# Key halves of an attention layer: a new order on all engines, the block sums on VectorE, bias additions moved to the first halves

## What was changed

In the first halves VectorE makes a pair's block sums after the first tile's scores are evicted, instead of ahead of them, and from the third pair on the row term ahead of the evictions. GpSimd there adds the bias to the tile of x (`xs_bias`) and stores the sum to `xbo`, which the second halves load in place of x. In the second halves VectorE makes the block sums too, GpSimd's residual additions wait for the last of them, its additions of O come one pair later, and the load of the first half's O moves accordingly. On ScalarE the copy of O stands between the two exponentials of the second tile (`row_sums` and `probs`, formerly one function); on VectorE the quantization comes behind the last score eviction, and `ffn_out` is split from its statistics, `norm2`. The maximum of a tile is taken in one instruction instead of two. A few feed-forward products at the end of a second half use other PSUM banks (`ffn_bank`), the following projection starts earlier, and the second half's x is loaded from the input and no longer from a bf16 copy (`xbh`), which is gone.

```diff
-    xbh = scratch("xbh", [B * 4 * 128, 8 * TBW], BF16)
     o1h = scratch("o1h", [B * S, D], F32)
+    xbo = scratch("xbo", [B * S, D], F32)
...
+        def ffn_bank(F, t):
+            if t == 1 and F % NP == NP - 3:
+                return 0
+            return 4 if t == 1 and F % NP >= NP - 2 else 6
+
         def ps_wait(e, E_, k):
-            if E_ // NP % 2 == 0:
-                e.wait_ge(ps_dv, 4 * (h0_pairs(E_) - 1) + k)
-            else:
-                e.wait_ge(ps_po, 4 * h1_index(E_) + k)
+            e.wait_ge(ps_dv, 4 * E_ + k)
...
-                        e.wait_ge(y_dv, 20 * (ph + 1))
                 for j in range(4):
+                    if p == 0 and t == 0 and j > 0:
+                        e.wait_ge(y_dv, 20 * ph + (17, 19, 18)[j - 1])
...
             def ffn(F, t):
-                I = 2 * h1_index(F) + t
+                I, bank = 2 * h1_index(F) + t, ffn_bank(F, t)
                 e.wait_ge(aqt_ld[t], 16 * (h1_index(F) + 1))
                 if I == 0:
                     e.wait_ge(wq_dv, 8)
+                elif F % NP == NP - 3 and t == 1:
+                    e.wait_ge(s_ev, 4 * (F + 3))
+                elif F % NP == NP - 2 and t == 1:
+                    e.wait_ge(o_dv, 5 * (F + 2))
+                    e.wait_ge(o_ac, 2 * (F + 2))
+                elif F % NP >= NP - 2:
+                    e.wait_ge(f_ev, I - 1)
                 else:
                     e.wait_ge(f_ev, I)
                 for h in range(2):
                     for c in range(8):
-                        mm = e.matmul(ps[:, 6 + h, :], aqT[t][:, c, :],
+                        mm = e.matmul(ps[:, bank + h, :], aqT[t][:, c, :],
...
-                e.wait_ge(vt_dv, 4 * (ph + 1))
+                e.wait_ge(vt_dv, 4 * ph + 2)
...
                     attend(L)
+                    if b + 1 < B:
+                        proj_q(b + 1, 0)
                     ffn(L - 1, 0)
                     ffn(L - 1, 1)
-                    if b + 1 < B:
-                        proj_q(b + 1, 0)
                     ffn(L, 0)
                     ffn(L, 1)
...
+            def vt_sum(ph, i):
+                if i == 0:
+                    e.wait_ge(v_ev, 16 * (ph + 1))
+                    e.wait_ge(y_ac, 8 * (ph + 1))
+                    e.wait_ge(y_dv, 20 * (ph + 1))
+                    e.tensor_tensor(out=TV1, in0=V12, in1=V11, op=SUB).then_inc(vt_dv, 1)
+                elif i == 1:
+                    e.wait_ge(vt_dv, 4 * ph + 1)
+                    e.tensor_tensor(out=TV2, in0=V22, in1=TV1, op=SUB).then_inc(vt_dv, 1)
+                elif i == 2:
+                    e.wait_ge(vt_dv, 4 * ph + 1)
+                    e.tensor_tensor(out=TV3, in0=V22, in1=V12, op=SUB).then_inc(vt_dv, 1)
+                else:
+                    e.wait_ge(vt_dv, 4 * ph + 2)
+                    e.tensor_tensor(out=TV4, in0=V21, in1=TV2, op=SUB).then_inc(vt_dv, 1)
...
-                step(e.tensor_reduce(out=col(smx(t, 2)), in_=col(smx(t, 0), 2),
-                                     axis=AX, op=MAXO))
-                e.wait_ge(v_step, steps[0])
-                step(e.tensor_scalar(out=col(smx(t, 3)), in0=col(smx(t, 2)),
-                                     scalar1=col(rtc(i)), scalar2=None, op0=ADD))
+                step(e.tensor_scalar(out=col(smx(t, 3)), in0=col(smx(t, 0)),
+                                     scalar1=col(smx(t, 1)), scalar2=col(rtc(i)),
+                                     op0=MAXO, op1=ADD))
                 e.wait_ge(v_step, steps[0])
...
+            def norm2(F, t):
+                I = 2 * h1_index(F) + t
+                X = XR[F % 3]
                 e.wait_ge(f_ev, I + 1)
...
                         if hf == 0:
-                            if p >= 1:
-                                p_sums(G - 1)
-                            row_term(G, 0)
+                            if p >= 2:
+                                row_term(G, 0)
                             scores_out(G, 0, 0)
+                            if p < 2:
+                                row_term(G, 0)
                             scores_out(G, 0, 1)
                             neg_max(G, 0)
-                            if p == 0:
-                                vt_sums2(ph)
-                            row_term(G, 1)
+                            if p == 0 and ph == 0:
+                                w_quant(6)
+                            elif p == 0:
+                                vt_sum(ph, 0)
+                            elif p == 1:
+                                vt_sum(ph, 1)
+                            else:
+                                p_sums(G - 1)
+                            if p >= 2:
+                                row_term(G, 1)
                             scores_out(G, 1, 0)
+                            if p < 2:
+                                row_term(G, 1)
                             scores_out(G, 1, 1)
                             neg_max(G, 1)
+                            if p == 0 and ph == 0:
+                                w_quant(7)
+                                vt_sum(ph, 0)
+                            elif p == 1:
+                                p_sums(G - 1)
+                                vt_sum(ph, 2)
                             if p >= 1:
-                                for k in range(5):
+                                attend_out(G - 1, 0)
+                                attend_out(G - 1, 1)
+                            if p == 1:
+                                vt_sum(ph, 3)
+                            if p >= 1:
+                                for k in range(2, 5):
                                     attend_out(G - 1, k)
                         else:
                             scores_out(G, 0, 0)
@@ -1028,62 +1072,91 @@
                                 norm1(G - 2, 0)
                             scores_out(G, 0, 1)
                             neg_max(G, 0)
-                            if p == 0:
-                                vt_sums2(ph)
+                            if p <= 1:
+                                vt_sum(ph, 2 * p)
                             if p >= 2:
+                                p_sums(G - 1)
                                 a_scale(G - 2, 0)
                             if p >= 3:
                                 ffn_out(G - 3, 0)
+                                norm2(G - 3, 0)
                             scores_out(G, 1, 0)
                             if p >= 2:
                                 norm1(G - 2, 1)
+                            scores_out(G, 1, 1)
+                            if p == 1:
+                                p_sums(G - 1)
+                            neg_max(G, 1)
+                            if p == 0:
+                                vt_sum(ph, 1)
+                            elif p == 1:
+                                vt_sum(ph, 3)
+                            if p == 2:
+                                for k in range(4):
+                                    attend_out(G - 1, k)
                                 quant(G - 2, 0)
-                            scores_out(G, 1, 1)
-                            neg_max(G, 1)
+                                a_scale(G - 2, 1)
+                                attend_out(G - 1, 4)
+                                quant(G - 2, 1)
+                                continue
                             if p >= 2:
+                                quant(G - 2, 0)
                                 a_scale(G - 2, 1)
+                            if p >= 1:
+                                attend_out(G - 1, 0)
                             if p >= 3:
                                 ffn_out(G - 3, 1)
                             if p >= 1:
-                                attend_out(G - 1, 0)
+                                attend_out(G - 1, 1)
+                            if p >= 3:
+                                norm2(G - 3, 1)
+                            if p >= 1:
+                                attend_out(G - 1, 2)
                             if p >= 2:
                                 quant(G - 2, 1)
                             if p >= 1:
-                                for k in range(1, 5):
-                                    attend_out(G - 1, k)
+                                attend_out(G - 1, 3)
+                                attend_out(G - 1, 4)
...
-            def softmax(G, t):
-                i, hf = 2 * (G % NP) + t, G // NP % 2
+                elif n == 11:
...
+
+            def probs(G, t):
+                i, hf = 2 * (G % NP) + t, G // NP % 2
                 if hf == 1:
...
                     for G in range(G0, G0 + NP):
                         p = G - G0
                         if hf == 0:
-                            softmax(G, 0)
+                            row_sums(G, 0)
+                            probs(G, 0)
                             if p >= 1:
                                 attend_out(G - 1, 0)
-                            softmax(G, 1)
```

(167 more changed lines are left out.)

133 lines of the change are left out of this document (56 added, 77 removed).

## The program it belongs to

```python
# x: (16, 4096, 1024) f32, all weights 1024 x 1024
def attn(x):
    Q = x @ W1 + b1; K = x @ W2 + b2; V = x @ W3 + b3
    a = softmax(einsum('bse,bte->bst', Q, K) / 32)
    return einsum('bst,bte->bse', a, V) @ W4 + b4
def ffn(x):
    w_scale = mean(abs(weight)) + 1e-8
    wq = clip(round(weight / w_scale), -1, 1)
    a_scale = max(abs(x), axis=-1) + 1e-8
    aq = round(clip(x / a_scale * 127, -128, 127))
    return einsum('bsi,oi->bso', aq, wq) * (w_scale * a_scale / 127)
x = layernorm(x + attn(x))
out = layernorm(x + ffn(x))
```

## Where the time went without the edit

| | before |
|---|---|
| median time, us | 2976.61 |
| profiled execution, us | 2983.39 |
| its span on the slowest core, us | 2981.8 |
| TensorE matmul busy | 2556.5 us (86%) |
| VectorE busy | 1632.0 us (55%) |
| ScalarE busy | 1203.5 us (40%) |
| GpSimd busy | 906.4 us (30%) |
| granted TensorE clock, cores 0 to 7 | 0.933, 0.937, 0.933, 0.929, 0.922, 0.925, 0.912, 0.910 |

### One profiled run, no edit

How to read it: one execution, slowest core, us unless ns; L and a number is a source line. 1 busy time by engine, 2 the same in 40 slices (tenths; PEclk the granted TensorE clock), 3 DMA queues, 4 the chain that set the end, 5 groups by cost and what they waited for, 6 DMA issues and landing times.

```text
span 2981.8 us, 36715 instructions; the slowest of 8 cores (2936.8 to 2981.8 us)
## 1 busy us (share of the span) xinstructions
PE 2556.5 (86%) x10954; PEld 1100.8 (37%) x10954; DVE 1632.0 (55%) x2838; ACT 1203.5 (40%) x1867; POOL 906.4 (30%) x586
## 2 busy tenths in 40 slices
PE   7788899998978887988669989999999798898875
PEld 3333343443433333333224433444433333333332
DVE  2636545454446666666546534454435456766665
ACT  0132333333255555555422232423223455555563
POOL 2000000000065556655610000000002655665553
PEclk9999999999989999999889978998889788999998
DMA  9943455546134554455594254444442454445543
GB/s 172 206 158 96 110 123 130 121 128 170 48 85 107 141 142 107 115 132 134 128 160 158 68 100 122 118 130 117 113 124 53 96 135 124 121 110 141 142 104 87
DMA packets 437026, 363.67 MB, mean 122 GB/s; under 512 B 345056, under 2 KB 379872, under 8 KB 434272
## 3 DMA queue, kind: packets, MB, share of 16 engines
q1 hardware_dynamic: 377200, 191.43, 27.3%
q0 software_dynamic: 59488, 167.79, 22.6%
q10 hardware_dynamic: 144, 2.10, 0.2%
HBM read 206.06 MB, written 96.47 MB: 101 GB/s over the span
## 4 chain that ended last, share of the span: by engine, by line
PE 41%; DVE 21%; DMA 15%; issue 11%; ACT 6%; SPq 3%; POOL 1%; DVEq 1%; another core or an unknown queue 0%; ACTq 0%; POOLq 0%
PE ps L498 15%; PE ps L474 11%; DMA xr<-o1h 5%; PE ps L305 4%; DMA PT<-Pb 4%; PE ps L387 4%; PE ps L400 3%; DMA out<-xr 3%; DVE xr L954 2%; DVE stats L920 2%; DVE scor L833 2%; DVE zq L938 2%; DMA aqT<-aqb 2%; SPq L1589 2%; DVE junk L842 1%
## 5 line engine op out<-in xcount | busy, mean ns | idle before, releaser
L474 PE MATMUL ps<-xc,qtt 128*128 128x512 bf16 x4096 | 966.4, 397 | 106.9 <-DVE scor L833 80.0
L474 PEld LDWEIGHTS ps<-xc,qtt 128*128 128x128 bf16 x4096 | 412.5, 101 | 647.5 <-issue 280.9
L1185 ACT ACTIVATE Pb<-scor,stats 128x2048 bf16<-128x2048 f32 x128 | 255.8, 1999 | 691.1 <-DVE stats L859 524.7
L833 DVE TENSOR_SCALAR_CACHE_REDUCE scor<-ps 128x1024 f32<-128x1024 f32 x256 | 310.3, 1223 | 257.6 <-PE ps L474 256.9
L498 PE MATMUL ps<-VP,PT 128*128 128x512 bf16 x1024 | 297.4, 443 | 147.7 <-ACT O L1214 140.9
L1409 POOL DMA_DIRECT2D xs<-xt x128 | 72.2, 564 | 764.7 <-DVE junk L842 681.1
L498 PE MATMUL ps<-VTm,PS 128*128 128x512 bf16 x1024 | 253.3, 400 | 43.2 <-DVE scor L833 34.6
L488 PE MATMUL ps<-wqT,aqT 128*128 128x512 fp8e4 x1024 | 244.7, 395 | 48.1 <-DVE xr L954 29.3
L1204 ACT ACTIVATE Pb<-scor,stats 128x2048 bf16<-128x2048 f32 x128 | 256.3, 2002 | 12.1 <-ACT stats L1201 0.4
L498 PE MATMUL ps<-VP,PS 128*128 128x512 bf16 x1024 | 255.4, 406 | 5.9 <-DVE O L885 5.1
L1401 POOL DMA_DIRECT2D qtt<-qts x64 | 58.4, 912 | 588.6 <-DVE VP L801 227.4
(11 more groups left out here) (173 smaller groups left out, 3111.1 us busy)
## 6 DMA issues: line engine op xcount, KB each, us to landing
xs<-xt POOLq DMA_DIRECT2D x128, 512.0 KB, 4.3
qtt<-qts POOLq DMA_DIRECT2D x64, 512.0 KB, 5.9
o1h<-O SPq DMA_DIRECT2D x32, 1024.0 KB, 4.4
xr<-o1h POOLq DMA_DIRECT2D x32, 1024.0 KB, 6.5
out<-xr SPq DMA_DIRECT2D x64, 512.0 KB, 3.4
qts<-VP SPq DMA_DIRECT2D x32, 512.0 KB, 3.5
x<-xf POOLq DMA_DIRECT2D x8, 1024.0 KB, 27.4
xc<-xf POOLq DMA_DIRECT2D x8, 1024.0 KB, 56.8
```

The lines of the kernel that those rows point to most:

```text
L474: mm = e.matmul(ps[:, j, :], qtt[(G + 1) % 2][:, c, t * 128:(t + 1) * 128], XC[j][:, c, :], start=(c == 0), stop=(c == 7))
L833: e.tensor_scalar(out=scor[:, t, jp * 1024:(jp + 1) * 1024], in0=ps[:, 2 * jp:2 * jp + 2, :], scalar1=1.0, scalar2=NEG_BIG, op0=MUL, op1=MAXO,
L1185: e.activation(out=Pb[:, t, :], in_=scor[:, t, :], func=AF.Exp, scale=INV32, bias=col(smx(t, 4)), accum_out=col(smx(t, 5))).then_inc(e1_ac, 1)
```

## Forecast, written ahead of the run

The prediction took TensorE to set the pace inside the key halves, losing time only to short stalls and half-clock matmuls behind them. Savings of 192, 86 and 20 us gave 2977 - 298, about 2680 us, range 2590 to 2800.

## On the chip

The kernel now needs 13.3% less time.

The kernel after takes 2581.91 us, the median of 4 runs; the ratio to the kernel before is 0.8667 (0.8631 to 0.8702). Some executions had the cores of one die at a lower clock; ratios and traces are of undisturbed cores, but for the kernel before, whose core 7, shown here, ran one first half (1720 to 2220 us) at a granted clock of 0.85. The forecast was 2680 us, so the gain is about 100 us larger than said, and the time lies 8 us under the low end of the range.

The account below looks back on a forecast made before the run.

Parts of the forecast that it names:

- 192 us in the second halves: Second halves: each pair falls from 41.97 to 36 us, which over 32 pairs saves 192 us.
- 86 in the first: First halves: block sums and row term moved behind the eviction each pair waits 2.2 us for; 2.7 x 32 = 86 us won.
- the rebuilt ends: Rebuilt ends, together with the dropped copy of x: may give 20 us.
- a pair at 36 us: Second halves: TensorE needs 33 us a pair and took 41.97; not all is won, so 36 us.
- VectorE at 28 us a pair: Second halves: VectorE, busy 28 us a pair before, stays near 28 with the sums and less contention.
- The mechanism that was named: Second halves: of 9 us missing a pair, 5.4 wait for O's copy; the rest is late score eviction and slow matmuls.
- less contention with GpSimd: Second halves: quantization lasted 3.37 us while GpSimd added; GpSimd loses four 2.13 us block sums and two bias additions a pair.
- the named waits: Second halves: TensorE's 5.4 us wait for ScalarE's copy of O, and a late last score eviction behind a 3.37 us quantization.
- the prediction's stall: Second halves: TensorE waits 5.4 us a pair for ScalarE's copy of O, behind the second exponential and logarithm.
- an engine nearly idle: First halves: the bias additions and stores that come in land on a GpSimd nearly idle there.
- The strongest way to the other side: VectorE at 31 of 33 us delays second-half evictions; first-half stores and reloads delay row terms 3 us a pair: about 2990 us.

## Looking back

### Why the prediction was right in direction and too small

The main cause of the gain is the new order of the engines' lists in the second halves, above all that ScalarE no longer waits for the load of the first half's O at the head of its list. With the new order, but the block sums and the bias additions of the second halves kept on GpSimd, the two second halves took 1246.8 us instead of 1473.6: 227 of the 283 us that the whole change saves there. The whole kernel took 2618.35 us (ratio 0.8828), which also holds what the moved block sums save in the first halves; the smaller changes, such as a tile's maximum in one instruction and the other PSUM banks at the end, were in that run too and were not tried alone. The work taken off GpSimd without the new order shortened the second halves by 13 us, less than the cores of the kernel before differ among themselves (1466.1 to 1491.0). With only the scaling of the loaded O put back at the head of ScalarE's list, the kernel took 2789.23 us, ratio 0.9362 instead of 0.8667: over half of the gain is lost.

**The sum.** The forecast was 192 us in the second halves, 86 in the first and 20 for the rebuilt ends and the dropped copy of x, in all 2680 us. The traces show 283, 99 and 22 (the start of the run). The measured time lies 8 us under the range of 2590 to 2800.

**The step that failed: a pair at 36 us, as VectorE at 28 us a pair would not let everything be won.** A pair takes 32.81 us, TensorE's 152 matmuls without a gap: (36 - 32.8) x 32 = 102 us, about the 98 us by which the time was missed. Even 28 us is less than the 33 that TensorE needs, so it gave no reason for 36. VectorE takes 25.5 us a pair, 78% busy, and is hardly late: over the whole second half of the first sequence TensorE waits 12.8 us for it, 10.2 of them at once some 100 us after its start. What TensorE waits for most there is the transposes of quantized tiles at the end of the half, 45.3 us in 5 waits.

**The mechanism that was named was not the one that carried it.** The prediction read TensorE's longest wait, 5.4 us for ScalarE's copy of O, and forecast the gain from moving the copy and the quantization and from less contention with GpSimd. Moving the copy alone changed nothing (ratio 0.9973, 0.9933 to 1.0013): its wait fell to 2.12 and 0.54 us and others grew. The load of O stood in ScalarE's waits with 109.0 of 400 us and was not read; that ScalarE was only 56% busy there hides it. By the lists and the waits it belongs to a loop over the three residual buffers: output store, load of O, scaling, exponentials behind it, norms, feed-forward result, output store. ScalarE works its list in order, so a scaling that was not needed yet held the exponentials that the next products needed. With the scaling moved behind the first tile's exponentials, together with the copy, the ratio was 0.9659; with the quantization moved as well it was 0.967, which is the same within the intervals. Nor did less contention carry it: in the new order with GpSimd's work kept the quantizations still took 2044 ns on average, and a pair 34.2 us. The Trainium skill, Perfetto Trace Analysis, under Tensor Engine Instruction (MATMUL, LD_WEIGHTS), says that ScalarE, VectorE and GpSimd take their instructions strictly first in, first out; the traces agree: with the scaling back at the head of the list, the exponentials start only behind its wait of 13.99 us, though the maximum that they need is ready 5.7 us before that wait ends.

**Once the load is out of the way, the named waits count.** With the copy put back behind the second exponential in the new order the kernel took 2681.3 us instead of 2581.91. So the prediction's stall was real but second in line. Of the order's 227 us in the second halves (1473.6 - 1246.8) the copy, the scaling and the quantization, moved in the kernel before, give 99; in the trace of that run TensorE waits next for VectorE's addition of O, which stands behind the feed-forward result. How the rest divides among that addition, the later additions of O on GpSimd and SyncE's order was not tried.

**GpSimd's relief is worth what is left.** From the new order with GpSimd's former work to the whole change the second halves fall by another 56 us. With the bias additions moved but the block sums still on GpSimd they took 1242.1 us, so it is the sums on VectorE that bring nearly all of it.

**First halves: the block sums right, the bias additions not free.** The forecast was that the block sums, moved behind the evictions, cost nothing there, 86 us in all, and that the bias additions with their stores land on an engine nearly idle. With both moves, but the rest of the lists as before, the first halves took 1007.2 us (987 in the median of the cores), against 1080.9 (1080) in a run that left them as they were: 74 to 93 us. Against cores 0 to 3 of the kernel before (1077 to 1081 us) the kernel after gains some 77 us in the first halves and not the 99 of the core shown. In the new order the bias additions and stores, with the reloads behind them, cost some 17 us: 1001 us in the median of the cores of the kernel after, 984 in that of the run with all of GpSimd's former work. The prediction had put this at nothing. As the second halves with the sums on GpSimd gain 5 us from it (1246.8 to 1242.1), moving the bias additions did not pay there: 2633.56 us with the move, 2618.35 without (ratios 0.8899 and 0.8828, with intervals apart). Whether it pays beside the sums on VectorE was not tried.

**The strongest way to the other side did not come.** It had VectorE, with the sums at 31 of 33 us a pair, make evictions late, and the stores and reloads delay the first halves by 3 us a pair, 96 us in all. VectorE takes 25.5 us and makes nothing late in the steady pairs, and the delay in the first halves is the 17 us above.

### What to carry to other kernels

Ask of each engine's list what stands at its head when it waits, not only what the bottleneck waits for: an early request for something not yet needed, on an engine that is half idle, can set the pace of all lists. Whether it does is shown by moving it, not by its length: ScalarE waits 88.6 of 400 us in the kernel after as well, for a norm's statistics, and TensorE is busy 97% of that stretch. A loop through few buffers (store, load, use, store) shows as two DMA waits of the same tile on two engines; ask for the load's result as late as its user allows. A wait that shrinks without a change in the time is a sign that something else sets it.

### What was not expected of the hardware

A VectorE quantization of 128x1024 f32 to bf16 takes 0.69 us alone and 3.37 us when a GpSimd addition starts just behind its start: begun at 1132.86, it ends at 1136.23, 0.56 us after the end of the addition that started at 1133.31 and took 2.36. The mean of 2061 ns in a second half of the kernel before is a mix: ten quantizations of 3.0 to 3.4 us, each with such an addition, and nine of 0.69 without one. With the sums and the bias additions off GpSimd all take 0.69. With the sums alone on GpSimd two of 22 take 5.55 us; there two additions follow one another closely, and the quantization ends 0.56 us after the second. The Trainium skill, SBUF — State Buffer, under SBUF: two separate sides, tells of a port pair that VectorE and GpSimd share under an exclusive lock, so that the loser is blocked for the whole instruction; by that the delay would be the addition's rest and not a share of it, and the trace agrees with its end behind the addition. The same section gives the pair to whichever starts first; by the start times of the profile the quantization had begun 0.45 us ahead, and it was the one held, so in this the measurement differs. On this kernel the delay cost little: with it gone and the order kept, the pair was still 43.2 us, and with it kept in the new order 34.2.
